# Root and scatters of one feed-forward block in a row on Pool, rows announced in four parts, tile 0 loaded ahead of the constants

### Which function is being tuned?

```python
x = _layernorm(x + attn(x, Wqa, Wqb, Wkva, Wkvb, Wout, bout))
x = _layernorm(x + xattn(x, ctx_1024, ctx_1024, Wq, bq, Wk, bk, Wv, bv, Wo, bo))
x = _layernorm(x + ffn(x, W1, b1, W2, b2, Wg, bg))

def _layernorm(x, axis=-1, eps=1e-05):
    m = jnp.mean(x, axis=axis, keepdims=True)
    v = jnp.var(x, axis=axis, keepdims=True)
    return (x - m) / jnp.sqrt(v + eps)

def ffn(x, W1, b1, W2, b2, Wg, bg):
    idx = jnp.argmax(jax.nn.softmax(x @ Wg + bg), axis=-1)
    h = jax.nn.gelu(jnp.einsum('bld,edf->belf', x, W1) + b1[None, :, None, :], approximate=False)
    y = jnp.einsum('belf,efd->beld', h, W2) + b2[None, :, None, :]
    return jnp.einsum('beld,ble->bld', y, jax.nn.one_hot(idx, 4))
```

### What was edited?

- Pool: the scatters of block z now follow the root of block z directly, in every step; the waits on block z-1 ahead of the root are gone, and each scatter waits for its own quarter of the rows.
- VectorE: each of the four operations that write `on` adds one to `on_done`; before, only the last did.
- SyncE: the first part of the constants ends after `gmask` (four columns more), and tile 0 of `xT` is issued between the two parts.
- ScalarE: it waits for the four small weights before it issues `wsm` and what follows, and makes a one-element copy into `b2_r` after its DMA issues.

```diff
@@ block.sync
-            rot = _C["sin"][1]
+            rot = _C["gmask"][1]
             sp.dma_start(cst[:, 0:rot], consts[:, 0:rot]).then_inc(rot_loaded, 16)
+            sp.dma_start(xT[0][:], xT_t[0]).then_inc(xT_loaded[0], 16)
             sp.dma_start(cst[:, rot:], consts[:, rot:]).then_inc(cst_loaded, 16)
 
             def step(t, k, i):
-                if live(t):
+                if live(t) and t > 0:
                     after(sp, S.qkv, t - 4)
                     sp.dma_start(xT[k % 4][:], xT_t[t]).then_inc(xT_loaded[k % 4], 16)
@@ block.scalar
+            act.wait_ge(lat_loaded, 64)
             act.dma_start(wsm[:], wsmall).then_inc(bb_loaded, 16)
...
             act.wait_ge(S.setup_p, 4)
+            cp(b2_r[0:1, 0:1], padrows[0:1, 0:1])
@@ block.vector, block_step
                     for q in range(BK):
-                        m = V.tensor_scalar(on[(k - 2) % 4][:, q, :], rr[k % 2][:, q, :], mv3[k % 2][:, q, 0:1], rstd3[k % 2][:, q:q + 1],
-                                            ALU.subtract, ALU.mult)
-                    m.then_inc(S.on_done, 1)
+                        V.tensor_scalar(on[(k - 2) % 4][:, q, :], rr[k % 2][:, q, :], mv3[k % 2][:, q, 0:1], rstd3[k % 2][:, q:q + 1],
+                                        ALU.subtract, ALU.mult).then_inc(S.on_done, 1)
@@ block.gpsimd, block_step
-                def scatter(b, kb):
-                    carry(pool, cst_loaded)
-                    after(pool, S.on_done, b)
-                    after(pool, S.ids_done, b)
-                    for q in range(BK):
-                        Q.indirect_dma_start(out, bass.IndirectOffsetOnAxis(ids[kb % 4][:, q:q + 1], 0), on[kb % 4][:, q, :], None,
-                                             bounds_check=TOKENS - 1, oob_is_err=False).then_inc(stored[kb % 4], 16)
-
                 if live(z_, BLOCKS):
-                    after(pool, S.on_done, z_ - 1)
-                    after(pool, S.ids_done, z_ - 1)
                     after(pool, S.ve3_done, z_)
                     tt(rstd3[k % 2][:], ve3[k % 2][:], K.half[:, 0:BK], ALU.pow).then_inc(S.rstd3_done, 1)
-                if live(z_ - 1, BLOCKS - 2):
-                    scatter(z_ - 1, k - 3)
-                if isinstance(z_, int) and z_ >= BLOCKS - 2:
-                    scatter(z_, k - 2)
+                    after(pool, S.ids_done, z_)
+                    for q in range(BK):
+                        after(pool, S.on_done, z_ * BK + q)
+                        Q.indirect_dma_start(out, bass.IndirectOffsetOnAxis(ids[(k - 2) % 4][:, q:q + 1], 0), on[(k - 2) % 4][:, q, :], None,
+                                             bounds_check=TOKENS - 1, oob_is_err=False).then_inc(stored[(k - 2) % 4], 16)
```

### What does the profiler show before the change?

How to read it: one execution, slowest core, us unless ns; L and a number is a source line. 1 busy time by engine, 2 the same in 40 slices (tenths; PEclk the granted TensorE clock), 3 DMA queues, 4 the chain that set the end, 5 groups by cost and what they waited for, 6 DMA issues and landing times. The chain is left out here.

```text
span 690.8 us, 19335 instructions
## 1 busy us (share of the span) xinstructions
PE 628.0 (91%) x6050; PEld 509.7 (74%) x6050; DVE 554.4 (80%) x2582; ACT 510.9 (74%) x1935; POOL 459.4 (66%) x785
## 2 busy tenths in 40 slices
PE   3689999999999999999999999997868999999960
PEld 2367888888888888888888888886755777777650
DVE  1569999999999999999999999997754565565540
ACT  1689999999999999999999999995522433433410
POOL 3445657787777777777777777774654466666673
PEclk9999999999999999999999999998967999999995
DMA  4101011111111111111111111102603544554210
GB/s 124 37 16 36 25 31 38 33 49 33 38 43 33 45 35 33 48 33 41 40 33 47 34 37 44 33 26 73 181 17 109 147 148 142 169 150 128 72 33 8
DMA packets 43831, 42.15 MB, mean 61 GB/s; under 512 B 7934, under 2 KB 35621, under 8 KB 43730
## 3 DMA queue, kind: packets, MB, share of 16 engines
q1 hardware_dynamic: 37408, 31.77, 16.3%
q0 software_dynamic: 4480, 8.53, 3.7%
q10 hardware_dynamic: 1842, 0.61, 0.5%
HBM read 30.47 MB, written 11.20 MB: 60 GB/s over the span
## 5 line engine op out<-in xcount | busy, mean ns | idle before, releaser
L700 ACT ACTIVATE gl<-ps,wr 128x512 f32<-128x512 f32 x76 | 52.1, 687 | 85.1 <-PE ps L543 83.4
L1096 POOL DMA_INDIRECT routed_rows<-x,ipos x64 | 67.6, 1056 | 55.9 <-POOL x L1093 54.9
L1101 POOL TENSOR_TENSOR kx<-qTk,cst 128x512 f32<-128x512 f32 x64 | 66.6, 1041 | 47.5 <-ACT qTk L689 44.0
L1119 POOL DMA_INDIRECT out<-on,ids x76 | 75.1, 988 | 23.6 <-issue 23.0
L543 PE MATMUL ps<-xrT,wr 128*128 128x512 f32 x152 | 70.6, 608 | 0.9 <-DVE xrT L1011 0.9
L549 PE MATMUL ps<-wr,gl 128*128 128x128 f32 x608 | 71.3, 275 | 0.1
L549 PEld LDWEIGHTS ps<-wr,gl 128*128 128x128 f32 x608 | 69.5, 192 | 0.8 <-issue 0.5
L676 ACT ACTIVATE pr<-ps,nmx 128x64 f32<-128x64 f32 x256 | 62.8, 372 | 0.0
L666 ACT ACTIVATE pr<-ps,nmx 128x64 f32<-128x64 f32 x256 | 60.1, 330 | 0.4 <-DVE nmx L904 0.4
L1067 POOL TENSOR_TENSOR rstd<-ve,cst 128x1 f32<-128x1 f32 x64 | 36.1, 564 | 21.5 <-DVE ve L835 21.3
L543 PEld LDWEIGHTS ps<-xrT,wr 128*128 128x128 f32 x152 | 28.2, 196 | 29.9 <-issue 29.9
(11 more groups left out here) (202 smaller groups left out, 2260.8 us busy)
## 6 DMA issues: line engine op xcount, KB each, us to landing
wr<-wpack SPq DMA_DIRECT2D x19, 514.5 KB, 3.4
xr<-routed_rows SPq DMA_DIRECT2D x19, 264.0 KB, 2.7
xT<-xT_in SPq DMA_DIRECT2D x64, 64.0 KB, 2.3
x_in<-x SPq DMA_DIRECT2D x64, 64.0 KB, 2.1
cT<-cT_in SPq DMA_DIRECT2D x64, 64.0 KB, 2.0
routed_rows<-padrows SPq DMA_DIRECT2D x7, 264.0 KB, 2.5
b2b<-b_rows SPq DMA_DIRECT2D x19, 64.0 KB, 3.4
out<-on,ids POOLq DMA_INDIRECT x76, 2.2
```

The lines of the kernel that those rows point to most:

```text
L700: nc.scalar.activation(gl[(k - 1) % 2][:, fc, :], hid[fc][:], ACT.Gelu, bias=wr[(k - 1) % 4][:, FF + FC * E + fc:FF + FC * E + fc + 1]).th ...
L1096: Q.indirect_dma_start(xs, bass.IndirectOffsetOnAxis(ipos[s // 4 % 2][:, (s % 4):(s % 4) + 1], 0), x2[s % 8][:], None, bounds_check=DUMMY ...
L1101: tt(kx[s % 2][:].rearrange("p (b g k) -> p b g k", b=2, g=G), qTk[s % 2][:, P:2 * P].rearrange("p (b k) -> p b k", b=2).unsqueeze(2).broa ...
L1119: Q.indirect_dma_start(out, bass.IndirectOffsetOnAxis(ids[kb % 4][:, q:q + 1], 0), on[kb % 4][:, q, :], None, bounds_check=TOKENS - 1, oob ...
```

### What were the times without the change?

| what | value |
|---|---|
| time, median of 3 | 692.88 us (692.46 to 694.93) |
| profiled execution, its own time | 692.62 us |
| its span in the profile | 690.8 us |
| busy: PE / DVE / ACT / POOL | 628.0 / 554.4 / 510.9 / 459.4 us |
| POOL, `out` scatters (L1119) | 76, 75.1 us busy |
| POOL, `rstd` of the blocks (L1126) | 19, 19.8 us busy |
| chain that ended last | POOL 1% of the span, issue 1%; the rest is not followed |

### What was predicted before the run?

It took TensorE to set the pace mid feed-forward, Pool the tail, and the wait for tile 0 the start. 692.9 us less 3.8 for the tail and 2.2 for the start gave 686.9 us, range 684.6 to 690.0.

### What happened to the run time?

New time over old: 0.9927, so faster.

| what | before | after |
|---|---|---|
| time, median | 693.17 us (5 runs) | 688.08 us (5 runs, 686.81 to 690.05) |
| ratio after to before | | 0.9927, 95% interval 0.9909 to 0.9944 |
| profiled execution, its own time | 692.62 us | 686.81 us |
| span of that profile | 690.8 us | 684.9 us |

The kernel became 0.7% faster, 5.1 us by the medians. The forecast was 686.9 us, with 684.6 to 690.0 as its range.

A forecast was written before the change was run, and what follows sets the result against it.

The forecast's parts named there:

- The start, forecast at 2.2 us: First projection: tile 0 lands earlier, removing up to 2.67 us of waiting; estimated gain 2.2 us, inherited by the tiles behind.
- ScalarE issues its loads later: At the start: named with Pool's work on the constants in holding the estimated gain to 2.2 us.
- The cycle of Pool: Feed-forward blocks: 1.48 us root to first scatter, 4.84 for four scatters, 1.04 for the root; 7.36 us against TensorE's 7.46.
- Nothing gained or lost in the middle: Middle of the feed-forward stage: the later root ends at 657.3 us, where its rows began at 657.4 anyway.
- the root sliding back by 0.9 us: Middle blocks: each root follows its block's predecessor's scatters on Pool and comes about 0.9 us later.
- The tail, forecast at 3.8 us: End of the kernel, set by Pool: 3.0 us from an earlier last root plus 0.83 us from root to first scatter.
- the 0.83 forecast: Tail: 0.83 us fall away between the last root and its first scatter.
- The part ahead of it, forecast at 3.0 us: Tail: Pool is free for the last root at 671.1 us in place of 674.10, 3.0 us sooner.
- The way to a slower kernel: Blocks: waits stretch three scatter gaps, Pool's cycle grows to 10 us, near 730 us; slower by over 0.5% had chance 0.07.
- the small margin between the two cycles: Blocks: the margin of 0.1 us per block between Pool and TensorE could by itself cost 1 to 3 us.

The follow-up runs named there:

- the start of the change alone: Kernel before with only tile 0 between the two parts of the constants, ScalarE's wait for the small weights and its early copy: 689.93 us against 693.39.
- the blocks' part alone: Kernel before with only Pool's new order in the blocks and the four-part announcement of the rows: 692.07 us against 693.39, ratio 0.9987.

### Why was the prediction right in its time and wrong in its parts?

The main cause of the outcome is the start. With the start of the change alone the kernel took 689.93 us against 693.39 before, 3.5 us less, and the whole change takes 5.1 us off. The rest comes from the tail; with the blocks' part alone the kernel took 692.07 us, 1.3 us less, a difference whose interval just reaches zero, while the trace shows the tail 1.8 us shorter. The forecast of 686.9 us had 2.2 us for the start and 3.8 for the tail. That the time lay in its range is luck in part: the start was 1.3 us better than forecast and the tail 2.0 us worse, and the two misses nearly cancelled.

**The start, forecast at 2.2 us.** The mechanism was right in the main: tile 0 ahead of the constants, the table load out of the way, Pool's work on the constants as the next limit, and the tiles behind inheriting all of it. The size was off: the first transposes came 3.54 us earlier, and TensorE's last product 4.12 us. The forecast read the 2.67 us of idle time ahead of the first projection as all due to tile 0; 0.71 us of it stayed with tile 0 there, as the weights of the projection were ready only then, so tile 0 gave 1.96. The step that failed was "ScalarE issues its loads later" as a cost. It was a gain: with ScalarE's loads held back until the four small weights had landed, the first small product, which makes those weights of the projection, began at 4.53 us in place of 5.77, 1.24 us earlier. The two make the projection 3.20 us earlier, and the rest, 0.34 us, came between it and the transposes, from the early table load. With the wait and the early copy both left out, the first small product began at 6.07 us and the transposes at 13.92; with the copy alone left out at 4.75 and 12.59; with both in at 4.53 and 12.02. So by the transposes the new order of the loads gave 1.6 us and the wait 1.3. The copy gave 0.4 to 0.6 here, as Pool's work on the constants came next; in three kernels in which Pool had its constants over 1 us sooner, the transposes followed the projection up to 1.2 us sooner than without the copy. Of the difference between 3.54 us at the transposes and 4.12 us at TensorE's end the runs say little: the attention part itself took between 519.6 and 522.0 us in eight profiles, from these transposes to the first root of a block, without relation to the edits.

**The cycle of Pool, a root and four scatters, forecast at 7.36 us, just under TensorE's 7.46.** This is the step that failed for the tail. The cycle measured 7.55 us, just over. The gap from root to first scatter was even shorter than forecast, 1.25 us against 1.48; but the first scatter took 1.41 us, where the forecast's sum had 1.03 from the kernel before. VectorE's sum of rows and bias, with both inputs in SBUF, was now already running when that scatter started, by 0.19 us. In the kernel before the two also overlapped, by about 0.5 us, but there the second scatter of a block came first, by some 0.46 us, and took 0.97 us; the old rows gave no sign of the cost. With that sum made a step earlier, the first scatter took 1.04 us, roots followed at TensorE's pace again, and the kernel took 685.86 us.

**Nothing gained or lost in the middle, with the root sliding back by 0.9 us.** It slid by 1.03 us in the first step, about as forecast, and by 0.1 us more in each block after (0.4 us in one of them). Before, the root of the last block but one stood at 662.83 us, which is 658.71 beside TensorE's earlier end; now it stands at 661.68: 2.97 us back. TensorE lost nothing by this: the first root of a block and TensorE's last product both came 4.12 us earlier than before (532.05 and 663.59 us). It was the tail that paid.

**The tail, forecast at 3.8 us.** From TensorE's last product to the end of Pool's last scatter it was 14.60 us and is 12.77: 1.8 us. The part from the last root to its last scatter shrank by 1.07 us (8.21 to 7.14), a little more than the 0.83 forecast. The part ahead of it, forecast at 3.0 us, gave 0.76: the slide took back 2.1 us of it and the longer last cycle the rest. With the sum made earlier the tail is 10.80 us, so the 3.8 us (14.60 - 10.80) are there once the cycle fits under TensorE's.

**The way to a slower kernel.** The forecast feared that the wait ahead of each scatter keeps its preparation from overlapping the scatter before, so that gaps of 0.30 us become 1.2. The gaps stayed at 0.30 us. It also said that the small margin between the two cycles could cost 1 to 3 us by itself; that is what happened, with 2 us. A kernel 0.4% slower than before was near at hand in another way: with the rows announced once per block and not in four parts, root to first scatter took 2.02 us, the cycle 7.94 us, and the kernel 695.89 us against 693.39.

### What carries over to other kernels?

When two engines' cycles lie within 2% of each other, a sum of durations from the old schedule does not tell which one leads: a new order puts other operations side by side, and each term has to be read again for what will already be running when it starts. A backlog that grows by 0.1 us per block is invisible in the middle and is paid in full at the end, so look at how far the last stage stands behind the leading engine in the last block. At the start, a load that nothing needs yet is not free, even on another queue: holding it back gave nearly as much (1.3 us at the first transposes) as moving the needed one forward (1.6 us). And an idle time is put down to what came last: taking that away leaves what came just before it, here 0.71 of 2.67 us.

### What did the runs show of the hardware?

A scatter on Pool that starts while VectorE adds two tiles from SBUF is held until about the end of that sum. In the kernel after, the overlap was 0.50 us (the scatter starts at 656.43, the sum ends at 656.93) and the scatter took 1.41 us in place of 1.03; once the overlap was 0.22 us and it took 1.12. With the sum made earlier a later scatter overlapped by 0.22 us and took 1.08 in place of 0.97. In these rows, in all of which the sum started first, the excess is the overlap less some 0.12 us each time. The timeline of the kernel after, the long and the short overlap:

```profile
588.07 0.69 DVE L994 TENSOR_TENSOR rr<-xr,b2b 128x512 f32<-128x512 f32 x1
588.54 1.12 POOL L1121 DMA_INDIRECT out<-on,ids  x1 [1.54 <-DVE on L1018]
...
656.25 0.68 DVE L994 TENSOR_TENSOR rr<-xr,b2b 128x512 f32<-128x512 f32 x1
656.43 1.41 POOL L1121 DMA_INDIRECT out<-on,ids  x1 [1.25 <-DVE on L1018]
...
657.77 0.87 DVE L1000 BATCH_NORM_STATS2 st<-rr 128x6 f32<-128x128 f32 x4
658.15 0.97 POOL L1121 DMA_INDIRECT out<-on,ids  x1 [0.30 <-issue]
```

The statistics (L1000), with one input, stretch no scatter. Nor does a sum that begins when the scatter is under way; the kernel before, where the scatter starts 0.45 us first and the overlap is 0.53 us:

```profile
657.97 0.98 POOL L1119 DMA_INDIRECT out<-on,ids  x1 [0.30 <-issue]
658.42 0.68 DVE L991 TENSOR_TENSOR rr<-xr,b2b 128x512 f32<-128x512 f32 x1
```

Of the 16 scatters of that kernel that start 0.24 to 0.52 us ahead of a sum, 15 took 0.97 or 0.98 us and one 1.07, and the sums took 0.68 or 0.69 us. The Trainium skill ("SBUF — State Buffer", section "Who interferes with whom") states that a VectorE instruction with two SBUF inputs contends with a GpSimd instruction that reads SBUF, and that whichever comes first holds the shared interface while the other blocks. Where the sum comes first the rows agree with it, at 0.38 us for an overlap of 0.50; where the scatter comes first, no row here shows the sum held up. That the read in question is that of the scatter's indices was not tried.

A scatter on Pool needs about 0.87 us from the end of the operation that it waits for to its own start (647.67 + 0.34 to 648.89; with the rows announced once, 670.50 to 671.37), where its waits are met only then; behind another scatter, whose waits were met, it is 0.30 us.
